# GpSimd's long instructions in pieces, ScalarE's transfers one to a step, and one shared part moved behind the routed experts

**Profile.** One profiled execution on the slowest core, in us unless ns is written; L12 is line 12 of the kernel. 1 busy time (PEld: TensorE's weight loads), 2 busy tenths in 40 slices (PEclk: granted clock), 3 DMA queues, 4 the chain that ended last, 5 costly groups with the idle time before them and its releaser, 6 DMA issues.

```text
span 618.2 us, 13046 instructions
## 1 busy us (share of the span) xinstructions
PE 553.3 (90%) x5106; PEld 300.9 (49%) x5169; DVE 429.3 (69%) x1286; ACT 368.6 (60%) x455; POOL 147.5 (24%) x162
## 2 busy tenths in 40 slices
PE   5898989999999999998999999899999967988880
PEld 4343545555455455445545554446455433447730
DVE  7798677889789789877967787897973048313323
ACT  3673867667766766675776767666768823224420
POOL 6720098700000220000004210060010043700054
PEclk9998999999999999999999999999999997999995
DMA  4554013124331550205101010101200240113323
GB/s 106 140 115 121 1 66 127 33 44 65 57 59 35 79 167 2 39 14 159 33 9 41 2 40 13 28 3 39 70 28 3 78 128 17 52 51 103 87 68 102
DMA packets 46180, 37.45 MB, mean 61 GB/s; under 512 B 4904, under 2 KB 42024, under 8 KB 45928
## 3 DMA queue, kind: packets, MB, share of 16 engines
q1 hardware_dynamic: 34680, 21.57, 13.6%
q0 software_dynamic: 2768, 9.61, 6.7%
q10 hardware_dynamic: 8672, 5.45, 2.9%
HBM read 23.90 MB, written 12.06 MB: 58 GB/s over the span
## 4 chain that ended last, share of the span: by engine, by line
PE 72%; DVE 11%; issue 5%; ACT 5%; POOL 2%; DMA 2%; ACTq 1%; SPq 0%; POOLq 0%; DVEq 0%
PE psum L772 16%; PE psum L505 14%; PE psum L424 9%; PE psum L414 7%; PE psum L381 5%; DVE junk L434 5%; PE psum L1127 3%; ACT work L848 3%; POOL kd L1035 2%; PE psum L391 2%; PE psum L1596 2%; PE psum L1053 2%; PE psum L519 2%; PE psum L1044 1%; PE psum L1046 1%
## 5 line engine op out<-in xcount | busy, mean ns | idle before, releaser
L434 DVE CUSTOM_DVE_ANT_0 junk<-psum,logits 128x512 bf16<-128x512 f32 x512 | 340.1, 691 | 75.7 <-PE psum L424 30.2
L848 ACT ACTIVATE work<-psum 128x1024 f32<-128x1024 f32 x256 | 251.4, 1021 | 92.1 <-PE psum L772 90.7
L772 PE MATMUL psum<-qd,kd 128*128 128x256 bf16 x1024 | 156.0, 273 | 9.6 <-ACT work L848 4.0
L505 PE MATMUL psum<-work,v_aug 128*9 128x256 f32 x2048 | 151.9, 379 | 0.7 <-ACT av_sb L837 0.7
L772 PEld LDWEIGHTS psum<-qd,kd 128*128 128x128 bf16 x1024 | 98.4, 98 | 55.5 <-issue 15.1
L424 PE MATMUL psum<-kd,qz 128*32 128x512 bf16 x904 | 89.1, 384 | 7.3 <-DVE row_max L434 7.2
L414 PE MATMUL psum<-kd,qz 128*128 128x512 bf16 x225 | 85.9, 384 | 3.4 <-DVE row_max L434 2.8
L505 PEld LDWEIGHTS psum<-work,v_aug 128*9 128x9 f32 x2048 | 51.7, 90 | 42.4 <-issue 2.3
L414 PEld LDWEIGHTS psum<-kd,qz 128*128 128x128 bf16 x286 | 27.9, 98 | 50.7 <-DVE row_max L434 39.0
L424 PEld LDWEIGHTS psum<-kd,qz 128*32 128x32 bf16 x904 | 23.6, 94 | 49.1 <-DVE row_max L434 25.4
L434 DVE DVE_READ_ACCUMULATOR2_ANT row_max<- 128x1 f32 x512 | 42.6, 83 | 0.0
(11 more groups left out here) (248 smaller groups left out, 540.0 us busy)
## 6 DMA issues: line engine op xcount, KB each, us to landing
qd<-q_parts SPq DMA_DIRECT2D x24, 96.0 KB
sorted_tokens<-zero_rows POOLq DMA_DIRECT2D x8, 256.0 KB, 4.8
kd<-L_ffn_gate_up_proj SPq DMA_DIRECT2D x1, 2048.0 KB, 9.9
kd<-sorted_tokens SPq DMA_DIRECT2D x8, 256.0 KB, 2.8
expert_outputs<-preT ACTq DMA_DIRECT2D x8, 256.0 KB, 2.3
k_parts<-work SPq DMA_DIRECT2D x6, 256.0 KB, 3.6
qd<-q_parts SPq DMA_DIRECT2D x24, 64.0 KB
k_parts<-kd POOLq DMA_DIRECT2D x6, 256.0 KB, 2.8
```

The costliest lines, as they stand in the source:

```text
L434: dve.tensor_tensor_reduce(out=junk[:, c % 2, :], in0=psum[:, S1B + c % 2, :], in1=logits[:, t % 2, nt, half * CH:(half + 1) * CH], scale= ...
L505: mm = pe.matmul(avp[32 * j:32 * j + DH + 1, g % 2, :], v_aug[:, vb, m, g * GH + j, :], probs[:, g % 2, j, m, :], start=(m == 0), stop=(m ...
L772: mm = pe.matmul(s2p[:, m, :], kd[:, b, h, keys], qd[:, h, :], start=False, stop=True, skip_group_check=True)
L848: act.activation(probs[:, g % 2, h % GH, 4 * st:4 * st + 4, :], s2p[:, 4 * st:4 * st + 4, :], ACT.Exp).then_inc(exp_done, 1)
```

**Starting point.**

| what | value |
|---|---|
| device time, median of 3 runs | 620.5 us (619.94 to 629.37) |
| profiled execution: its own time, its span | 620.18 us, 618.2 us |
| TensorE matmul busy over the span | 553.3 us (90%) |
| VectorE, ScalarE, GpSimd busy | 429.3, 368.6, 147.5 us |
| TensorE busy from 282 to 288 us | 4.19 us of 6 |
| GpSimd's wait before its first key load | 4.96 us |
| granted TensorE clock 511 to 519 us, 551 to 563 us, 601 to 618 us | 0.59, 0.86, 0.60 |

**Computes.**

```python
def attn(x):                                  # x: 2 x 1024 x 128, 16 heads of 8
    pre = silu(x @ Wpre + bpre)
    logits = einsum('bnc,bmc->bnm', pre, pre) / sqrt(128)
    q, k, v = heads(x @ Wq), heads(x @ Wk), heads(x @ Wv)
    score = einsum('bhnd,bhmd->bhnm', q, k) / sqrt(8)
    a = softmax(pi[0] * logits[:, None] + score)
    return merge(einsum('bhnm,bhmd->bhnd', a, v)) @ Wproj + bproj + x

def ffn(hidden):                              # 2048 tokens, 16 experts, top 1
    logits = hidden @ router_w.T
    s = sigmoid(top1_only(logits))            # all others -inf
    routed_in = hidden[None] * s.T[:, :, None]
    gate, up = split(einsum('nth,nhf->ntf', routed_in, gate_up_proj))
    expert_sum = einsum('ntf,nfh->nth', up * silu(gate), down_proj).sum(0)
    shared = silu(hidden @ shared_gate_w.T) * (hidden @ shared_up_w.T) @ shared_down_w.T
    return shared + expert_sum

sa, ca, ga, sb, cb, gb = split(silu(c) @ wmod)      # |ga|, |gb| at least 0.25
h = layernorm(x) * (1 + ca) + sa
x = x + ga * attn(h)
h = layernorm(x) * (1 + cb) + sb
x = x + gb * ffn(h)
```

**Patch.** Three things. GpSimd's copies, subtractions, negation and fills for batch element 1 are issued in halves or in pieces of 256 columns or two heads, with waits counted accordingly. ScalarE's seven transfers of block 4 stand one behind each of the steps 0 to 6, no longer all behind step 0. Shared part 2 goes from ahead of the routed experts to behind them, on TensorE, ScalarE and VectorE; the register loads of the expert numbers come two to each step of part 1.

```diff
--- before.py
+++ after.py
@@ -675,15 +675,16 @@
 
         def act_early_task(act, t, step):
 
-            if (t, step) == (4, 0):
+            if t == 4 and step < 7:
                 act.wait_ge(s2_done, BPB * STEPS)
-                act.dma_start(w_raw[:, 0, :, :], shared_gate_w.rearrange("(k p) c -> p k c", p=P)).then_inc(w_back, 16)
-                act.dma_start(w_raw[:, 1, :, :], shared_up_w.rearrange("(k p) c -> p k c", p=P)).then_inc(w_back, 16)
-                act.dma_start(w_raw[:, 2, :, :], shared_down_w.rearrange("p (k c) -> p k c", c=P)).then_inc(w_back, 16)
-                act.dma_start(r_raw, router_w).then_inc(w_back, 16)
-                act.dma_start(wmod_rows, wmod[:, 3 * C:6 * C]).then_inc(w_back, 16)
-                act.dma_start(x_back[0], tokens[:, 0:NT, :]).then_inc(back_loaded, 16)
-                act.dma_start(h_back[0], h_dram[:, 0:SEQ]).then_inc(back_loaded, 16)
+                dst, src, done = ((w_raw[:, 0, :, :], shared_gate_w.rearrange("(k p) c -> p k c", p=P), w_back),
+                                  (w_raw[:, 1, :, :], shared_up_w.rearrange("(k p) c -> p k c", p=P), w_back),
+                                  (w_raw[:, 2, :, :], shared_down_w.rearrange("p (k c) -> p k c", c=P), w_back),
+                                  (r_raw, router_w, w_back),
+                                  (wmod_rows, wmod[:, 3 * C:6 * C], w_back),
+                                  (x_back[0], tokens[:, 0:NT, :], back_loaded),
+                                  (h_back[0], h_dram[:, 0:SEQ], back_loaded))[step]
+                act.dma_start(dst, src).then_inc(done, 16)
             elif (t, step) == (6, 24):
                 act.wait_ge(c_ready, 2 * (BLOCKS - 1))
                 act.wait_ge(h_stored[1], 16)
@@ -755,7 +756,7 @@
                         if ah == 0 and st == 0 and ahead[0] == BPB:
                             pe.wait_ge(k_loaded, 96)
                             pe.wait_ge(minus_k_loaded, 96)
-                            pe.wait_ge(kd1_filled, 3)
+                            pe.wait_ge(kd1_filled, HEADS + 1)
                     more = ahead is blk or not last
                     values = not (first and g == 0)
                     if more and (st == 0 or not values):
@@ -1219,15 +1220,14 @@
             pe_shared_back(pe, 0)
             pe.wait_ge(table_done, 1)
             experts = []
-            for n in (1, 2):
-                for k in range(5):
-                    pe_shared(pe, n, (k,))
-                    if len(experts) < MOE_CHUNKS:
-                        experts.append(pe_tile_experts(len(experts)))
-                pe_shared_back(pe, n)
-
-            pe.wait_ge(act_sb, 12)
-            pe.wait_ge(acc_done, 3)
+            for k in range(5):
+                pe_shared(pe, 1, (k,))
+                for c in range(2 * k, min(2 * k + 2, MOE_CHUNKS)):
+                    experts.append(pe_tile_experts(c))
+            pe_shared_back(pe, 1)
+
+            pe.wait_ge(act_sb, 8)
+            pe.wait_ge(acc_done, 2)
             pe.wait_ge(w_back, 16 * 7)
             pe_moe_turn(pe, 0, 0)
             pe_moe_up(pe, 0, 0, experts, begin=True)
@@ -1249,8 +1249,9 @@
                 step(c, c % 2, begin=(c == 0), left=min(3, MOE_CHUNKS - c))
             pe_moe_down(pe, MOE_CHUNKS - 1, experts)
             pe.wait_ge(y_sb, MOE_CHUNKS)
-            pe_shared(pe, 3)
-            pe_shared_back(pe, 3)
+            for n in (2, 3):
+                pe_shared(pe, n)
+                pe_shared_back(pe, n)
 
         def ffn_act(act):
             act.wait_ge(a_ps, 4)
@@ -1266,8 +1267,7 @@
             act.wait_ge(top_done, 1)
             act.activation(tok[:, 1, :], tok[:, 0, :], ACT.Exp, scale=-1.0).then_inc(exp_top, 1)
             act_shared(act, 0, range(2, 4))
-            for n in (1, 2):
-                act_shared(act, n)
+            act_shared(act, 1)
             act_moe_x(act, 0)
             act_moe_silu(act, 0, 0, begin=True)
             act_moe_x(act, 1)
@@ -1282,7 +1282,8 @@
 
             moe_loop(act, step)
             act_moe_y(act, MOE_CHUNKS - 1, 1)
-            act_shared(act, 3)
+            for n in (2, 3):
+                act_shared(act, n)
 
         def ffn_dve(dve):
             scores = psum[:, MISC, 0:256].rearrange("p (t e) -> p t e", e=EXPERTS)
@@ -1377,9 +1378,8 @@
             dve.tensor_scalar(tile_expert[:, :], tab_e, float(EXPERTS - 1), None, ALU.min).then_inc(table_done, 1)
             dve_shared(dve, 0, range(2, 4))
             dve_shared_back(dve, 0)
-            for n in (1, 2):
-                dve_shared(dve, n)
-                dve_shared_back(dve, n)
+            dve_shared(dve, 1)
+            dve_shared_back(dve, 1)
             dve_moe_act(dve, 0, 0, begin=True)
 
             def step(c, u, begin=False, left=3):
@@ -1388,8 +1388,9 @@
                 dve_moe_turned(dve, c, begin=begin)
 
             moe_loop(dve, step)
-            dve_shared(dve, 3)
-            dve_shared_back(dve, 3)
+            for n in (2, 3):
+                dve_shared(dve, n)
+                dve_shared_back(dve, n)
 
             for n in range(NG):
                 b = n // 2
@@ -1519,36 +1520,46 @@
                     pool.dma_start(q_dram[1, part * DH:(part + 1) * DH, :, :].rearrange("d h n -> (d h) n"),
                                    src).then_inc(q_stored[1], 16)
 
-            for w, base in ((1, 0), (0, 4)):
+            halves = (slice(0, CH), slice(CH, 2 * CH))
+            for w, base in ((1, 0), (0, 8)):
                 p = [k_parts1[:, part, :] for part in range(3)] if w else q_parts1
-                pool.wait_ge(qk_out1, 2 + base // 2)
-                pool.tensor_copy(p[0], qk1[w]).then_inc(split1, 1)
-                pool.wait_ge(split1, base + 1)
-                pool.tensor_tensor(rest1[w], qk1[w], p[0], ALU.subtract).then_inc(split1, 1)
+                pool.wait_ge(qk_out1, 2 + base // 4)
+                for cols in halves:
+                    pool.tensor_copy(p[0][:, cols], qk1[w][:, cols]).then_inc(split1, 1)
+                pool.wait_ge(split1, base + 2)
+                for cols in halves:
+                    pool.tensor_tensor(rest1[w][:, cols], qk1[w][:, cols], p[0][:, cols], ALU.subtract).then_inc(split1, 1)
                 store_part(w, 0, p[0])
-                pool.wait_ge(split1, base + 2)
-                pool.tensor_copy(p[1], rest1[w]).then_inc(split1, 1)
-                pool.wait_ge(split1, base + 3)
-                pool.tensor_tensor(p[2], rest1[w], p[1], ALU.subtract).then_inc(split1, 1)
+                pool.wait_ge(split1, base + 4)
+                for cols in halves:
+                    pool.tensor_copy(p[1][:, cols], rest1[w][:, cols]).then_inc(split1, 1)
+                pool.wait_ge(split1, base + 6)
+                for cols in halves:
+                    pool.tensor_tensor(p[2][:, cols], rest1[w][:, cols], p[1][:, cols], ALU.subtract).then_inc(split1, 1)
                 store_part(w, 1, p[1])
-                pool.wait_ge(split1, base + 4)
+                pool.wait_ge(split1, base + 8)
                 store_part(w, 2, p[2])
                 if w:
-                    pool.tensor_scalar(minus_k1, k_parts1, -1.0, None, ALU.mult).then_inc(k_negated, 1)
-                    pool.wait_ge(k_negated, 1)
                     for part in range(3):
+                        for at in range(0, SEQ, 256):
+                            pool.tensor_scalar(minus_k1[:, part, at:at + 256], k_parts1[:, part, at:at + 256], -1.0, None,
+                                               ALU.mult).then_inc(k_negated, 1)
+                    for part in range(3):
+                        pool.wait_ge(k_negated, 4 * (part + 1))
                         pool.dma_start(k_dram[1, part * DH:(part + 1) * DH, :, :].rearrange("d h n -> (d h) n"),
                                        minus_k1[:, part, :]).then_inc(k_stored, 16)
             pool.wait_ge(k_stored, 96)
             pool.wait_ge(q_stored[1], 48)
             pool.wait_ge(h_stored[1], 16)
             pool.wait_ge(v_mm[1], 2)
-            pool.memset(kd[32:64, 1, :, :].bitcast(F32), ONE_PAIR).then_inc(kd1_filled, 1)
-            pool.wait_ge(kd1_filled, 1)
-            pool.memset(kd[96:128, 1, 1:, :].bitcast(F32), MINUS_ONE_PAIR).then_inc(kd1_filled, 1)
-            pool.wait_ge(kd1_filled, 2)
+            for h in range(0, HEADS, 2):
+                pool.memset(kd[32:64, 1, h:h + 2, :].bitcast(F32), ONE_PAIR).then_inc(kd1_filled, 1)
+            pool.wait_ge(kd1_filled, HEADS // 2)
+            for h in range(1, HEADS, 2):
+                pool.memset(kd[96:128, 1, h:min(h + 2, HEADS), :].bitcast(F32), MINUS_ONE_PAIR).then_inc(kd1_filled, 1)
+            pool.wait_ge(kd1_filled, HEADS)
             pool.memset(kd[64:128, 1, 0, :].bitcast(F32), 0.0).then_inc(kd1_filled, 1)
-            pool.wait_ge(kd1_filled, 3)
+            pool.wait_ge(kd1_filled, HEADS + 1)
 
             def load_keys(slot):
                 part = K_PART[slot]
```

**Estimate beforehand.** It took TensorE to bound the attention, and a chain through TensorE, gathers, VectorE and output store to bound the rest. Gains of 1.5 + 0.5 + 1.7 = 3.7 us led from 620.5 to 616.8 us, range 613.0 to 620.0.

**Effect.** New time over old: 0.9894, so faster.

The kernel with the change took 613.65 us, the median of five runs (613.23 to 615.64), beside 619.94 us for the kernel before in the same comparison: a ratio of 0.9894 with a 95% interval of 0.9856 to 0.9932. A few executions are in a slower state and some per cent longer; the ratios leave these out, so they differ a little from the quotients of the medians. The profiled execution took 614.34 us with a span of 612.3 us, 5.9 us less than the span of before.

A forecast was written before the change was run, and what follows sets the result against it.

The forecast's parts named there:

- the transfers: ScalarE at block 4: seven issues between two exponentials lose about 1.8 us of TensorE; 1.5 us comes back.
- the pieces: GpSimd's cast and VectorE on the chain get in each other's way for 1.43 us; halves shorten it, gaining 0.5 us.
- the tail: Routed experts onward: experts begin 7.5 us earlier, two shared parts stand behind them, end 613.7 and not 615.46; gain 1.7 us.
- the three mechanisms: Exponentials between single issues at block 4, shorter VectorE and GpSimd interference, earlier routed experts: 1.5, 0.5 and 1.7 us.
- what the pieces cost GpSimd: Split GpSimd instructions add a few tenths to GpSimd, which waits 4.96 us before its first key load.
- how long TensorE waits: Ahead of the routed experts, TensorE idles some 5 us for the first sorted tokens.
- The 0.3 us held back for the longest issue: ScalarE at block 4: of about 1.8 us lost, 1.5 us returns, as the 1.27 us issue may still show.
- The early steps: Tail: routed experts near 544 and not 551.48, 7.5 us earlier; 1 us clock charge; last sum ends at 607.6.
- The step that failed: End of the tail: four mixings of two operations, all left until then, take 6.1 us, ending at 613.7.
- charged 1 us for the clock: Routed experts after TensorE's idle time: at the granted clock of such stretches, 1 us is lost.

**Why the prediction was right in direction and too small in size.**

**The outcome and its main cause.** The change took 619.94 us to 613.65 us, ratio 0.9894 (0.9856 to 0.9932). Over eleven profiles of kernels with and without each part, two parts bring about the same and most of it: the moved shared part and the spread transfers. Moving the third shared part behind the routed experts shortened the stretch from the first load of sorted tokens to the last mixing from 73.06 us (mean of six profiles with the part ahead, 72.06 to 74.35) to 70.61 us (four with it behind, 69.98 to 71.02): 2.45 us. Spreading ScalarE's seven transfer issues shortened the stage around them from 26.82 us (mean of six, 26.18 to 28.54) to 24.64 us (five, all within 0.01): 2.2 us, or 1.8 us without the one profile of 28.54 us. GpSimd's pieces shortened the stage to its first key load from 63.38 us (seven, 63.18 to 63.63) to 62.59 us (four, 62.47 to 62.92): 0.8 us. Together 5.4 us, inside the measured interval. Timed alone, the moved part gave a ratio of 0.9948 (0.9923 to 0.9974), the transfers 0.9935 (0.9909 to 0.9961) and the pieces 1.0000 (0.9973 to 1.0027); with the first two together and the pieces left out it was 0.9933 (0.9906 to 0.9961), a smaller gain than their sum, though the interval overlaps that of the whole change.

**The forecast as a whole.** It said 616.8 us, range 613.0 to 620.0, by 1.5 us for the transfers, 0.5 us for the pieces and 1.7 us for the tail, 3.7 us in all. The measured 613.65 us lies inside the range, 0.65 us from its lower end. The direction and the three mechanisms held in the main. Every term was too small, two details were off without harm (what the pieces cost GpSimd, how long TensorE waits), and one difference between the two profiles was not in the sum at all.

**The transfers, 1.5 us forecast.** The stall cost 1.83 us between the two profiles, the 1.8 us read from TensorE's idle time, and all of it came back. The 0.3 us held back for the longest issue (1.27 us) were not needed: alone behind one exponential it took 0.35 us. What the forecast missed is that the stall can also bring TensorE's clock down. In one of six profiles with the seven issues together, one issue took 1.69 us, the granted clock read 0.74 and then 0.50 of full (the level of 1.2 GHz for 2.4) and the stage took 2.07 us more, 28.54 us. It fell in none of the five with the issues spread. Timed alone, the transfers gained 2.4 to 5.6 us, more than the 1.8 us of the stage at full clock; how often the clock falls there in timed runs is not known, so that difference stays open.

**The pieces, 0.5 us forecast.** That VectorE and GpSimd get in each other's way was right, the size small: 0.8 us. VectorE did not stand still there: its cast and subtraction of 16 elements, 0.20 and 0.23 us where GpSimd is quiet, took 0.73 and 1.78 us beside GpSimd's long instructions, and each ended with one of GpSimd's: the cast at 80.78 with a subtraction that ended at 80.71, the subtraction at 82.59 with a cast that ended at 82.49. With halves they took 1.00 and 0.67 us, and the second ended at 80.20, just as GpSimd's next cast began (80.18), and not with its end. So the cast became longer and the whole gain is in the subtraction, 1.78 or 1.79 us in all seven profiles without the halves and 0.66 or 0.67 us in all four with them. The Trainium skill, page "SBUF — State Buffer", section "SBUF: two separate sides", says that a VectorE operation with two SBUF inputs and a GpSimd operation that reads SBUF contend for one pair of ports, and that the one that starts first holds it for the whole instruction. The trace agrees in part. VectorE's subtraction before ended with GpSimd's cast, but it had started 0.64 us ahead of that cast, while GpSimd issued a store; and with halves it waited for none of them. That the halves shorten it is shown, by what way is not. Splitting the fills brought nothing: with the fills alone in pieces that stage took 63.48 us. The pieces were to cost GpSimd a few tenths; they cost 3.0 us (from the first exponential to the end of its fills 61.43 us for 58.43), of which the negation is 1.9 us (9.84 for 7.98). This did no harm, as it still waited 1.05 us before its first key load, where it was 4.96 us.

**The tail, 1.7 us forecast, 2.73 us in the pair of profiles.** The early steps held closely. The routed experts started 7.48 us earlier after the load (forecast 7.5), and from their start to ScalarE's last copy of expert outputs it took 37.72 us for 36.74, 0.98 us more (forecast 1). The last sum then started 65.71 us after the load for 60.18, 5.53 us later (forecast 5.75). That the end still came earlier is due to the gathers. Before, VectorE waited 4.16 and 3.68 us for them ahead of the last two pairs of mixing operations, in which the gathered expert outputs are added; after, no pair waited. It was so in all six profiles with the part ahead and in all five with it behind. The step that failed is the mixing: four pairs of operations were charged 6.1 us, by the spacing of 1.55 us of the first pairs before, and took 5.31 us, 1.33 us a pair. Before, those pairs ran beside GpSimd's gathers, two of which took 1.25 us for 0.95; after, the last gather had ended at 602.06 us and GpSimd was silent. That the two slow each other there was only read from the two traces, not tried.

**The clock in the wait.** The forecast had TensorE idle for some 5 us and charged 1 us for the clock. The charge was right as a difference, in part by luck, and hid a cost twice as large. TensorE waits 2.84 us for the first sorted tokens and not 5, as the shared part just ahead took it 14.95 us for 12.24, with gaps of up to 1.20 us between its steps. Two register loads stand in each of these steps where one stood; whether they make the gaps was not tried. In that wait TensorE's clock falls: it then reads 0.53 and 0.62 of full; the first gate and up matmuls take 3.77 us and not 1.99. The kernel before had no such wait and still paid in three of six profiles with the part ahead, where these matmuls took 3.28 to 3.67 us and the stretch to the last mixing 73.7 to 74.4 us, not 72.1 to 72.2, which is why the difference looked small. So with the part ahead, too, the clock there is worth 1.5 us or more. With 48 unused matmuls in the wait the clock read 1.00, the matmuls took 1.99 us, the stretch to the last mixing 68.41 us for 71.02 and 70.48, and the time was 612.59 us, ratio 0.9863 (0.9810 to 0.9916). This is one profile; its four timed runs (612.25 to 612.69 us) lie below all five of the whole change, but the intervals of the ratios overlap. The Trainium skill, page "TensorE: Matmul & The Clock Gate", section "HAM oscillation — how this bites in real kernels", tells of a kernel in which TensorE waits for a transfer before each group of matmuls and starts each group at the throttled clock. The trace agrees for this wait: the first matmuls behind it took 3.59 to 3.78 us in all four profiles where it was not filled.

**What was not in the sum.** 1.37 us of the 5.88 us between the two profiles came at 58 us, ahead of all that the change touches: the clock read 0.60 and 0.54 before and 1.00 after. The same changed program, profiled again, had it at 0.74 and 0.50 and started its first exponential at 61.81 us and not 60.35. So a fall there is no fixed mark of either program. It fell in all seven profiles without the halves and in one of four with them, and where it falls the 1.6 us from TensorE's first transposes of block 0 to the first exponential become 2.4 to 2.9 us. Whether the pieces shift the odds stays open: if they did, they would be worth more than 0.8 us, and the timed runs with the pieces alone (ratio 1.0000, 1.7 us to either side) show no gain. The start of block 0 moves for other reasons too: with the wait for sorted tokens filled the clock stayed at 1.00 and the first exponential came at 61.57 us; there the clock had read 0.57 from 22 to 26 us, where the two compared profiles have 1.00.

**What to carry to other kernels.**

A block of work moved behind a chain pays where something else was waited for at the end. Here the routed experts started 7.5 us earlier and the last sum came 5.5 us later, and the end still came 2.7 us earlier, because the last mixings had waited 4.16 and 3.68 us for gathers and no longer did. Transfer issues on an engine that computes were cheap one at a time between its instructions and dear in a row, and a stall that emptied TensorE cost its own length again in clock in one of six profiles. Before the difference of two single profiles is credited to a change, compare stage by stage, and take out the stages that the change cannot reach.

**What the hardware showed that was not expected.**

- TensorE's clock fell at 58 us without any long wait: in the kernel before TensorE was busy 2.40 us of the 4 us ahead of the fall, and its longest idle gap there was 0.44 us. With the same work up to there the clock fell in eight of eleven profiles and in three it did not.
- Of the seven issues in a row the longest took 0.98 to 1.69 us over six executions and the others 0.39 to 0.77 us; each of them alone took 0.34 to 0.39 us, once 0.54 us.
- With 48 matmuls that nothing uses in TensorE's wait, the stretch to the last mixing was 2.1 to 2.6 us shorter, in one profile beside two.
